# An inverted residual and a deformable convolution on one core: the depthwise of an image spread over four more ticks

### What is the reference?

```python
# layer 0
h = jnp.einsum('oc,bchw->bohw', w1, x)          # 96 -> 576 channels ("expansion")
h = relu(_bn(h, g1, b1, m1, v1))
h = _dwconv3x3(h, wdw)                          # 3x3, per channel ("depthwise")
h = relu(_bn(h, gdw, bdw, mdw, vdw))
out = jnp.einsum('oc,bchw->bohw', w2, h)        # 576 -> 96 ("project")
x = x + _bn(out, g2, b2, m2, v2)                # "residual"
# layer 1
...                                             # two FFTs, channel and spatial attention -> y = x * ca * sa
offset = _conv(aux, off_w, off_b, (1, 1))       # 18 channels: nine taps x (dx, dy)
gate = sigmoid(_conv(relu(_conv(aux, dg1_w, dg1_b, (1, 1))), dg2_w, dg2_b))
y_base = _conv(y, base_w, base_b, (1, 1))
sampled = _grid_sample_taps(y, px, py)          # bilinear samples at nine shifted points
y_def = einsum('bcthw,oct->bohw', sampled, def_w) + def_b
z = (1 - gate) * y_base + gate * y_def
zn = normalise(z over batch and pixels)
return relu(zn + x)
```

### What does the change do?

The window for the depthwise steps ends four ticks later (`TICKS - 4` in place of `TICKS - 8`). The last project and its two residuals move with it, and the residuals fall into ticks that already belong to the next image's expansion, so VectorE's stream looks them up under the older image; two waits and the store of layer 0's result are set to match. The four parts of `rows_and_weights` stand at ages 71, 71, 72 and 74 in place of 71, 72, 73 and 73.

```diff
-    for j, tick in enumerate((71, 72, 73, 73)):
+    for j, tick in enumerate((71, 71, 72, 74)):
         out.append((tick, "rows_and_weights", j))
@@ expand_schedule
-    first, end = 2, TICKS - 8
+    first, end = 2, TICKS - 4
@@
-assert PRODUCTS[-1][0] + SUM_LAG < TICKS and ATTEND[-1][0] + DVE_LAG < TICKS
+assert PRODUCTS[-1][0] < TICKS and ATTEND[-1][0] < TICKS
@@ sync
-                    if tick == START - 1 and old is not None:
+                    if tick == START + SUM_LAG and old is not None:
                         sp.wait_ge(s_x1, old.at(8, 8))
@@ begin (vector)
-                wait(dve, s_l0mm, ex.at(N_L0, 0))
+                wait(dve, s_l0mm, ex.at(N_L0, L0_USE["unit", N_U - 1, 1] + 1 - N_L0))
@@ iteration (vector)
-                    if ex is not None:
+                    done, age = expanding(tick, new, old) if age >= SUM_LAG else (old if tick >= START else at, age + TICKS)
+                    if done is not None:
                         for st, name, u, c in PRODUCTS:
                             if st + SUM_LAG == age and name == "project":
-                                residual(ex, u, c)
+                                residual(done, u, c)
```

### Where does the old version spend its time?

The page is one execution under the profiler, slowest core; times in us unless marked ns, Lnnn a source line. Parts: engine busy times, 40 slices in busy tenths (PEclk is TensorE's granted clock), DMA queues, the critical chain, the costliest instruction groups (busy, mean ns, idle before and its releaser), DMA issues.

```text
span 12137.6 us, 203216 instructions
## 1 busy us (share of the span) xinstructions
PE 9986.3 (82%) x60102; PEld 7932.5 (65%) x60102; DVE 10388.2 (86%) x23311; ACT 5376.2 (44%) x10441; POOL 8078.1 (67%) x7204
## 2 busy tenths in 40 slices
PE   5888988888888888888888888888888888888730
PEld 2677766667766666777666677666767766677630
DVE  7798898988889888888988888898888899987542
ACT  3444444444445444444544444444444444443212
POOL 0277777767777777777777677677767767777740
PEclk7798888888888888888888888878888887888755
DMA  0255555545555554555555455555455555545569
GB/s 20 73 157 159 159 154 160 152 142 155 161 157 154 158 151 145 156 160 157 155 158 152 143 154 161 154 152 159 145 149 156 159 150 156 160 141 164 173 193 295
DMA packets 642168, 1869.76 MB, mean 154 GB/s; under 512 B 148071, under 2 KB 258159, under 8 KB 622582
## 3 DMA queue, kind: packets, MB, share of 16 engines
q0 software_dynamic: 460800, 1416.04, 40.1%
q1 hardware_dynamic: 180220, 439.85, 11.8%
HBM read 1573.36 MB, written 280.77 MB: 153 GB/s over the span
## 4 chain that ended last, share of the span: by engine, by line
PE 44%; DVE 28%; issue 13%; ACT 6%; DMA 5%; POOL 2%; SPq 0%; DVEq 0%; ACTq 0%; POOLq 0%
PE bank L807 16%; DVE gbuf L1304 12%; PE bank L830 8%; DVE sums L1172 8%; PE bank L665 6%; PE bank L822 4%; POOL gbuf L617 2%; DMA xb<-x_scratch 2%; DMA corner_scratch<-cort 2%; PE bank L731 2%; PE bank L654 2%; PE bank L652 2%; PE bank L797 1%; PE bank L714 1%; PE bank L695 1%
## 5 line engine op out<-in xcount | busy, mean ns | idle before, releaser
L617 POOL DMA_INDIRECT gbuf<-corner_scratch,rowi x7200 | 8077.9, 1122 | 3648.6 <-issue 2022.2
L1304 DVE SCALAR_TENSOR_TENSOR gbuf<-gbuf,wts 128x192 f32<-128x192 f32 (+1 forms) x14400 | 4411.9, 361 | 454.4 <-DMA gbuf<-corner_scratch,rowi 403.5
L1172 DVE SCALAR_TENSOR_TENSOR sums<-hbuf,wdw,sums 128x784 f32<-128x784 f32 x3072 | 3172.9, 1033 | 27.8
L830 PE MATMUL bank<-wd,samp 97*128 97x96 f32 x14400 | 2229.0, 323 | 80.8 <-DVE zt L1312 79.9
L830 PEld LDWEIGHTS bank<-wd,samp 97*128 97x128 f32 x14400 | 2166.4, 239 | 128.7 <-DVE zt L1312 110.9
L807 PE MATMUL bank<-wc,aux 102*128 102x164 f32 x14400 | 2227.2, 311 | 19.5 <-DMA aux<-freq_scratch 19.5
L807 PEld LDWEIGHTS bank<-wc,aux 102*128 102x128 f32 x14400 | 2104.8, 196 | 137.5 <-issue 80.0
L1054 ACT ACTIVATE samp<-bank 96x384 f32<-96x384 f32 x2400 | 1161.3, 484 | 2131.1 <-PE bank L822 2114.7
L822 PE MATMUL bank<-ident,gbuf 128*96 128x128 f32 x7200 | 1445.6, 318 | 758.0 <-ACT zc L1065 400.2
L822 PEld LDWEIGHTS bank<-ident,gbuf 128*96 128x96 f32 x7200 | 941.4, 146 | 1164.8 <-issue 625.1
L665 PE MATMUL bank<-dwo,w2t 128*96 128x392 f32 (+1 forms) x2560 | 1011.6, 536 | 145.3 <-ACT hbuf L900 119.0
(11 more groups left out here) (149 smaller groups left out, 10230.4 us busy)
## 6 DMA issues: line engine op xcount, KB each, us to landing
corner_scratch<-cort SPq DMA_DIRECT2D x416, 384.0 KB
gbuf<-corner_scratch,rowi POOLq DMA_INDIRECT x7200
gbuf<-z_scratch SPq DMA_DIRECT2D x32, 1200.0 KB, 12.7
xb<-in_x SPq DMA_DIRECT2D x32, 1176.0 KB, 7.6
x_scratch<-xb SPq DMA_DIRECT2D x32, 1176.0 KB, 7.0
abuf<-sa_scratch SPq DMA_DIRECT2D x32, 1176.0 KB
xb<-x_scratch SPq DMA_DIRECT2D x32, 1176.0 KB, 16.3
out<-dwo SPq DMA_DIRECT2D x32, 1176.0 KB, 8.1
```

Source lines behind the costliest of these rows:

```text
L617: pool.indirect_dma_start(out=gbuf[:, k, 4 * a:4 * a + 4, :].rearrange("p a c -> p (a c)"), out_offset=None, in_=corner_d[sa.par], in_offs ...
L830: mm = pe.matmul(y_bank[:, 0:C], samp[:, k, tap, :], wd[:, tap, :], start=(tap == 0), stop=(tap == TAPS - 1))
L1172: dve.scalar_tensor_tensor(out=ends if tap == TAPS1 - 1 else acc, in0=hb[:, dy:dy + QUART, dx:dx + W], scalar=wdw[:, k, tap + 1:tap + 2], ...
L1304: ins = dve.scalar_tensor_tensor(out=to, in0=step, scalar=wts[:, sa.par, t, THIRD * th + a, axis:axis + 1], in1=to, op0=ALU.mult, op1=ALU.add)
```

### What were the times without the change?

| | before |
|---|---|
| median of three runs | 12126.52 us (12113.5 to 12154.34) |
| the profiled execution, its own time | 12140.27 us |
| its span in the trace | 12137.6 us |
| VectorE busy | 10388.2 us (86%) |
| TensorE matmuls busy | 9986.3 us (82%) |
| GpSimd busy | 8078.1 us (67%) |
| ScalarE busy | 5376.2 us (44%) |
| chain that ended last, by engine | PE 44%, DVE 28%, issue 13%, ACT 6%, DMA 5% |

### What was predicted before the run?

VectorE was taken to bound most of an iteration, TensorE the ticks after the last depthwise step. 9.2 - 4.5, nearly 5 us per image times 32, gave 150 us off 12126.52: 11975 us, between 11850 and 12120.

### Faster or slower?

New time over old: 1.0048, so close to no change.

The changed kernel took 12197.26 us, median of four runs (12186.19 to 12206.19), against 12123.86 us for the kernel before (12113.5 to 12154.34). The recorded ratio is 1.0048 with a 95% interval of 1.0031 to 1.0065 (the two medians alone give 1.0061): slower by half a percent, and outside the predicted range.

What follows compares the result with a forecast made beforehand.

Steps and rivals of the forecast that it cites:

- 9 moved steps: About 9 of 144 depthwise steps leave the stretch where VectorE is full, which loses about 9.2 us per image.
- the four new ticks: Ticks after the old last depthwise step: TensorE sets them at 3.5 us, then VectorE at 4.6; cost 4.5 us per image.
- the change removes no work: Whole iteration: steps only move from VectorE's full stretch into four ticks where it has room.
- The sum: Per image, 9.2 - 4.5, nearly 5 us; times 32 images, 150 us of 12126.52.
- the moved gate weights: Moving the gate weights saves at most half a microsecond of waiting.
- The other side: TensorE and depthwise do not overlap in the four ticks: 9.6 us more, kernel near 12200 us; slower had chance 0.12.

### Why was the prediction wrong?

The main cause of the slowdown: stretching the depthwise moved more than the depthwise. All four projects follow their steps, not the last alone, and all came one to four ticks later. That of the image's second quarter went from ticks 18 and 19 to ticks 21 and 22, from in front of TensorE's wait for y to behind it. TensorE then idled 212 us in the trace for y (6.9 us before), and did the project where FFT and corners already crowd it. Moved alone in the old kernel, by these three ticks, the project made it 2.03% slower, from 12143.95 to 12393.96 us. With y finished two ticks sooner in the changed kernel, TensorE's wait fell to 6.7 us and the time to 12116.5 us, some 79 of the near 115 us that the longer window costs. With the first nine units and their projects back at the old ticks, and everything else of the change kept, the kernel took 12074.33 us, 0.57% faster than the old one.

A second wait stands beside it, and no run parted the two: in ticks 18 to 25 VectorE waits 5.6 us per image for gathers, where it was 0.2, and still 4.0 us with y sooner. GpSimd issued those gathers without a pause, with their buffers free; its lead over VectorE was 9.7 us at tick 17 in place of 12.3. That VectorE used up this lead by passing ticks 61 to 17 in less time fits these numbers, and was not tried by itself.

- Forecast: over most of an image VectorE is full, and 9 moved steps take 9.2 us off it. The first half of this held, the size did not. Ten steps moved, but only five of them left ticks 61 to 17, where VectorE sets the pace. That stretch went from 152.9 us with the new row weights alone to 147.1 with the long window: 5.8 us, not 9.2. Three left ticks 18 to 35, where VectorE was just as full (busy 35.78 of 36.20 and 44.53 of 46.80 us before), and these ticks got longer all the same. The last two left ticks 36 to 49.
- Forecast: the four new ticks get longer, because VectorE becomes the slower engine, by 4.5 us. This did not happen. (The 361 ns of an interpolation in its sum is a duration that overlaps the next; the busy time is 780.1 / 2547 = 306 ns each, which makes the forecast cost nearer 3 us.) TensorE is the full engine from tick 36 to tick 60, not only after the last step; before the change VectorE already waited 7.4 us for it at tick 43, as a mean of 21 images. A moved step costs nothing there and saves nothing there: ticks 36 to 60 took 118.1 us before and 117.1 after.
- Forecast: the change removes no work, and only moves steps from a full stretch into ticks with room. This is the step that failed. The sum priced the steps and put at nothing the projects that follow them, and it took every microsecond off VectorE for a microsecond off the image. Per image the long window gained 5.8 us in ticks 61 to 17 and 0.3 in ticks 36 to 60, and lost 7.2 in ticks 18 to 25 and 1.0 in ticks 26 to 35, where VectorE waits 4.1 us for corners in place of 2.2: 2.1 us worse than the row weights alone.
- The rest of the loss is in the first images. The first interpolation of image 0 started at 526.2 us before, at 523.0 with the row weights alone and at 544.1 after. For image 0 the time between the last scaling of y and the convolution went from 63.2 to 78.1 us. With y two ticks sooner it is 77.9 us and the first interpolation starts at 539.6, so this delay is not TensorE's wait for y. That no gain sets it off, because no older image is being sampled yet, is argued and not shown.
- Forecast: the moved gate weights save at most half a microsecond of waiting. They brought more: alone they gave a ratio of 0.9953, and an iteration of 354.2 us in place of 355.5. The wait of VectorE for the sigmoid did go, 13.6 us in the whole trace before and none with the weights moved. The forecast looked at this wait alone. On the other side of it ScalarE stood still some 10 us per image in front of the sigmoid, for VectorE's sum (309.4 us in all), and TensorE right behind waited as long for ScalarE's copy of z (400.2 us in all its waits for that copy). With the row weights alone these are 164.8 and 72.9 us. That the remainder of the gain lies there fits these numbers; no run tried it by itself.
- The other side was foreseen at about 12200 us, by VectorE and TensorE not overlapping in the four ticks. The time came out so, the mechanism did not: those ticks lie in the stretch that kept its length.

What remains open: with y two ticks sooner TensorE's wait is gone, and the kernel still takes 12116.5 us, 23 us more than with the row weights alone, with 40.0 us in ticks 18 to 25 against 36.5. The trace has VectorE waiting 4.0 us for gathers there, against 0.2, and the first images starting later. Whether a GpSimd that is further ahead would give this back was not tried, and why its gathers take longer in three or four ticks of every iteration was not taken apart.

### What carries over to other kernels?

When one engine's work is stretched over a longer window, everything that follows it moves too, on every in-order engine; check for each moved piece what wait it stood in front of. Work of one stage that happens to fill another stage's wait is worth keeping there: here, moving it alone cost 7.9 us per image. Look also at the engine that feeds the full one, and by how much it is ahead: a stretch that gets shorter uses up that lead, and a gain can end in the next wait for it. Count a moved step as a gain only in the stretch where its own engine is the full one, and take that from busy times over the whole stretch that the schedule touches.

### What did the runs show of the hardware?

Around a wait, the same TensorE work took longer or shorter with the granted clock. Here are the changed kernel's busy times and granted clock before, in and after the wait for y:

```profile
5235.00:5242.00 7.00, 4.92 (x22) 4.30 (x22) 7.00 (x17) 2.03 (x4) 6.08 (x4) 0.50 0.28 85
5245.00:5251.00 6.00, 0.00 (x0) 0.00 (x0) 6.00 (x14) 0.65 (x1) 5.39 (x3) 0.50 0.32 98
5251.00:5254.40 3.40, 3.32 (x16) 3.20 (x17) 3.40 (x9) 0.98 (x2) 2.79 (x3) 0.50 0.79 212
5258.00:5262.00 4.00, 4.00 (x32) 3.41 (x31) 1.21 (x4) 2.18 (x5) 3.08 (x4) 1.00 0.96 335
```

The granted clock was 0.50, that is 1.2 GHz, through the idle time and for the 3.4 us of work after it, and the eight transposes of y took 1.84 us. The wait did not bring the clock down: it was at 0.50 in the 7.00 us in front of it as well, with TensorE busy for 4.92 of them. Before the change TensorE was busy with the project in front of the transposes, and there the clock had come up to 1.00 (2.4 GHz):

```profile
5211.00:5216.00 5.00, 4.81 (x18) 2.07 (x17) 5.00 (x13) 1.32 (x4) 4.39 (x3) 1.00 0.40 113
```

The same eight transposes then took 1.03 us. The Trainium skill ("TensorE: Matmul & The Clock Gate", Part 1) lists two states of the clock, 1.2 GHz and 2.4 GHz; the rows agree, with 0.50 and 1.00.
